# Pairwise sums of gathered rows on VectorE, written-out group loops, and a moved visit in a GNN kernel on one Trainium2 core

## The edit

Four edits:

1. **Pairwise sums.** DVE gets a function `add_pairs`. For each group it waits for the gathers of two tiles, adds the rows of both ends in place (one instruction of 128 x 512 fp32, both operands in SBUF), and the same for the other two tiles. It is called in DVE's `group(g)` for group g+1, behind `incidence(g - 1, 1)`. PE then waits for `pair_added` (once for two tiles) and transposes one block for each tile where it transposed two.
2. **Loops written out.** `run_groups` and SP's loop over the edge loads have no hardware loop any more.
3. **The general visit** is no longer between groups 61 and 62 on PE, but within group 62: behind `second_layer(62)`, `scatter(61, tile 0)` and `messages(62)`, and ahead of `first_layer(63)`. On DVE it stays behind group 61.
4. In group 62, `scatter(61, tile 0)` and `messages(62)` thereby come ahead of `first_layer(63)`.

```diff
+        pair_added = sem("pair_added")
...
         def run_groups(engine, group, start, after=None):
-            for g in range(start, 2):
-                group(g, g % 2, g // 2)
-            with engine.Fori(1, GROUPS // 2 - 2) as i:
-                for b in range(2):
-                    group(2 * i + b, b, i)
-            for g in range(GROUPS - 4, GROUPS + 1):
+            for g in range(start, GROUPS + 1):
                 group(g, g % 2, g // 2)
                 if after and g in after:
                     after[g]()
...
-            with sp.Fori(0, GROUPS // 2 - 1) as i:
+            for i in range(GROUPS // 2 - 1):
...
                 for t in range(GT):
-                    if k == 0:
-                        pe.wait_ge(ga_done[b][t], 16 * (n + 1))
-                        pe.wait_ge(gb_done[b][t], 16 * (n + 1))
-                    for end in range(2):
-                        mm = nc.tensor.matmul(z1t_bank[k][:, t * P:(t + 1) * P], got[:, b, t, end, part], ident[:, :],
-                                              start=False, stop=(end == 1), is_transpose=True, skip_group_check=True)
+                    if k == 0 and t % 2 == 0:
+                        pe.wait_ge(pair_added, 2 * g + (t // 2 + 1))
+                    mm = nc.tensor.matmul(z1t_bank[k][:, t * P:(t + 1) * P], got[:, b, t, 0, part], ident[:, :],
+                                          start=False, stop=True, is_transpose=True, skip_group_check=True)
...
+                more = isinstance(g, int) and g == LAST_W + 1
+                if more:
+                    scatter(g - 1, 1 - b, 0)
+                    messages(g)
+                    more_windows()
                 if nxt:
                     first_layer(g + 1, 1 - b, i + b, 0)
-                if past:
+                if past and not more:
                     scatter(g - 1, 1 - b, 0)
...
-                if now:
+                if now and not more:
                     messages(g)
...
-            run_groups(pe, group, FIRST + 1, {LAST_W: more_windows, LAST_W + 1: count_ends})
+            run_groups(pe, group, FIRST + 1, {LAST_W + 1: count_ends})
...
                 if past:
                     incidence(g - 1, 1)
+                if nxt:
+                    add_pairs(g + 1, 1 - b, i + b)
                 if makes:
                     one_hots(i + 2, tile0, b, (2,))
...
+            def add_pairs(g, b, n):
+                for half in range(2):
+                    tiles = slice(2 * half, 2 * half + 2)
+                    for t in (2 * half, 2 * half + 1):
+                        dve.wait_ge(ga_done[b][t], 16 * (n + 1))
+                        dve.wait_ge(gb_done[b][t], 16 * (n + 1))
+                    nc.vector.tensor_tensor(got[:, b, tiles, 0, :], got[:, b, tiles, 0, :], got[:, b, tiles, 1, :],
+                                            ALU.add).then_inc(pair_added, 1)
```

## The program it belongs to

```python
h = relu(layernorm(x))
# for every edge e = (src, dst):
z1 = concat([h[src], h[dst], edge_attr_64], axis=1) @ mW1 + mb1     # 320 -> 256
m  = relu(relu(z1) @ mW2 + mb2) @ mW3 + mb3                         # 256 -> 256 -> 128
summed = segment_sum(m, src) + segment_sum(m, dst)                  # onto the 1024 nodes
x = x + mlp3(concat([h, summed, attention(h)]))
# second layer: GCN with normalised adjacency counts, gelu, residual
```

## Baseline

| what | value |
|---|---|
| median of 3 runs | 864.43 us (861.62 to 865.44) |
| the profiled execution: its time | 866.98 us |
| the profiled execution: its span in the trace | 865.2 us |
| mean granted TensorE clock | 0.982 of full speed |
| PE busy | 829.7 us, 96% of the span |
| POOL busy | 565.3 us, 65% |
| DVE busy | 555.5 us, 64% |
| ACT busy | 493.8 us, 57% |
| HBM traffic | 89.36 MB moved by DMA, 103 GB/s mean |

### Profiler output for the unedited kernel

One profiled execution on the slowest core, in us unless ns is written; L12 is line 12 of the kernel. 1 busy time (PEld: TensorE's weight loads), 2 busy tenths in 40 slices (PEclk: granted clock), 3 DMA queues, 4 the chain that ended last, 5 costly groups with the idle time before them and its releaser, 6 DMA issues.

```text
span 865.2 us, 16743 instructions
## 1 busy us (share of the span) xinstructions
PE 829.7 (96%) x4774; PEld 659.5 (76%) x4774; DVE 555.5 (64%) x1321; ACT 493.8 (57%) x649; POOL 565.3 (65%) x532
## 2 busy tenths in 40 slices
PE   5968999999999999999999999999999999996988
PEld 3636887778888778888777888877888887785858
DVE  5736666676666666666666676666676666656543
ACT  3215666666666666666666666666656656662631
POOL 3077777777777777777777777777777777772000
PEclk9969999999999999999999999999999999997999
DMA  4234433333333333333333333333333333330000
GB/s 146 98 108 124 120 118 110 115 112 112 115 115 104 116 114 113 114 113 115 102 110 115 113 114 113 109 115 110 114 115 111 113 108 109 110 118 23 1 0 25
DMA packets 42258, 89.36 MB, mean 103 GB/s; under 512 B 11009, under 2 KB 17666, under 8 KB 42242
## 3 DMA queue, kind: packets, MB, share of 16 engines
q0 software_dynamic: 24576, 67.14, 25.3%
q1 hardware_dynamic: 17666, 22.03, 8.5%
HBM read 86.51 MB, written 2.62 MB: 103 GB/s over the span
## 4 chain that ended last, share of the span: by engine, by line
PE 91%; POOL 3%; DMA 2%; issue 2%; DVE 1%; ACT 1%; SPq 0%; DVEq 0%; POOLq 0%
PE bank L581 27%; PE bank L560 20%; PE bank L548 14%; PE bank L570 13%; PE bank L540 7%; PE bank L591 4%; PE bank L704 2%; POOL tab_sb L422 1%; POOL tab_sb L426 1%; DMA table_b<-tab_sb 1%; PE bank L663 1%; PE bank L500 1%; PE bank L503 0%; DMA b_row<-mb 0%; PE bank L671 0%
## 5 line engine op out<-in xcount | busy, mean ns | idle before, releaser
L422 POOL DMA_INDIRECT tab_sb<-table_a,ends_i x256 | 277.4, 1084 | 130.6 <-issue 69.5
L426 POOL DMA_INDIRECT tab_sb<-table_b,ends_i x256 | 277.8, 1085 | 78.0 <-issue 78.0
L916 DVE TENSOR_SCALAR inc<-dist,half_gap,times 128x1024 fp32r<-128x1024 f16 x256 | 209.6, 819 | 133.4 <-ACT dist L757 133.2
L757 ACT ACTIVATE dist<-iota_h,neg_mid 128x1024 f16<-128x1024 f16 x256 | 292.1, 1142 | 0.0
L751 ACT ACTIVATE h_sb<-bank,b_sb 128x512 f32<-128x512 f32 x128 | 87.4, 683 | 194.2 <-PE bank L560 194.2
L581 PE MATMUL bank<-inc,m_hi 128*128 128x512 f32 x512 | 170.0, 413 | 0.0
L548 PEld LDWEIGHTS bank<-ident,tab_sb 128*128 128x128 f32 x1024 | 116.2, 142 | 67.9 <-issue 59.3
L581 PE MATMUL bank<-inc,m_lo 128*128 128x512 f32 x512 | 159.8, 394 | 0.0
L900 DVE SCALAR_TENSOR_TENSOR h_lo<-bank,h_hi 128x512 fp32r<-128x512 f32 x128 | 88.0, 687 | 101.7 <-ACT h_hi L745 101.7
L548 PE MATMUL bank<-ident,tab_sb 128*128 128x128 f32 x1024 | 139.5, 280 | 8.4 <-DMA tab_sb<-table_b,ends_i 8.4
L745 ACT ACTIVATE h_hi<-bank 128x512 fp32r<-128x512 f32 x128 | 76.5, 598 | 103.2 <-PE bank L548 98.5
(11 more groups left out here) (169 smaller groups left out, 538.9 us busy)
## 6 DMA issues: line engine op xcount, KB each, us to landing
e_raw<-edge_attr_t SPq DMA_DIRECT2D x128, 128.0 KB
tab_sb<-table_a,ends_i POOLq DMA_INDIRECT x256, 2.8
tab_sb<-table_b,ends_i POOLq DMA_INDIRECT x256, 2.9
table_a<-tab_sb SPq DMA_DIRECT2D x1, 1024.0 KB, 4.6
table_b<-tab_sb SPq DMA_DIRECT2D x1, 1024.0 KB, 7.7
x_sb<-x SPq DMA_DIRECT2D x1, 512.0 KB, 4.4
w_sb<-mW SPq DMA_DIRECT2D x2, 256.0 KB, 3.6
out<-oh_key SPq DMA_DIRECT2D x4, 128.0 KB, 1.8
```

What stands on the lines that cost most here:

```text
L422: nc.gpsimd.indirect_dma_start(got[:, b, t, 0, :], None, table_a, bass.IndirectOffsetOnAxis(ap=ends_i[:, 0, tile:tile + 1], axis=0),).then ...
L426: nc.gpsimd.indirect_dma_start(got[:, b, t, 1, :], None, table_b, bass.IndirectOffsetOnAxis(ap=ends_i[:, 1, tile:tile + 1], axis=0),).then ...
L757: nc.scalar.activation(dist[:, t, :], iota_h[:, :], ACT.Abs, bias=neg_mid[:, bass.ds(g * GT + t, 1)]).then_inc(dist_ready, 1)
L916: nc.vector.tensor_scalar(inc[:, t, :], dist[:, t, :], half_gap[:, tile], times[:, tile], ALU.is_equal, ALU.mult).then_inc(inc_ready, 1)
```

## On the chip

Run time went down by 5.7%.

The changed kernel takes 816.17 us, the median of 9 runs (812.45 to 819.02), against 865.4 us for the kernel before (10 runs): a ratio of 0.9433 with an interval of 0.9409 to 0.9458. It is 5.7% faster. The forecast was 825 us, from 806 to 848.

A forecast was written before the change was run, and what follows sets the result against it. The prediction took PE to bound the kernel before, at 11.70 us a group. Gains of 36.4 us up to group 62 and 4.8 at the visit took 866.98 to 825.8; the forecast was 825 us, range 806 to 848.

The forecast's parts named there:

- The bound moves to POOL: In the 64 groups, POOL's gathers set the pace in place of PE, which waits 0.3 us a group.
- PE's own floor, 10.84 us: PE alone would need 10.84 us a group: 11.70 less 0.855 for half the transposes.
- The adds on DVE: Two adds a group on DVE, 0.69 us each, 1.3 for both, cost nothing if the gathers have landed.
- The adds on POOL: nothing: DVE's adds were taken to lengthen POOL's gathers by nothing, with 0.3 us a group kept for the range.
- The second rival: The adds delay POOL's gathers a little, 0.2 to 0.35 us a group: 837 to 846 us, chance 0.19.
- the fourth: Rival: the adds shut POOL's gathers out, 1.3 us a group, pace 12.4: 905 us, chance 0.07.
- POOL's pace, 11.1 us: Eight gathers of 1.39 us each with the gap make 11.1 us a group on POOL.
- The loops: nothing: Writing out the group loops was costed at nothing, since PE has no gap between pairs of groups.
- The visit: Group 62 with the moved visit takes about 17.1 us where it took 21.9: 4.8 us gained.
- The sum: 36.4 us up to group 62 plus 4.8 for the visit, 41.2 in all, off 866.98 gives 825.8 us.
- The Trainium skill's rule: Two statements on DVE's adds: contention with GpSimd reads (slower rival), or no stall of descriptor writing (used in the sum).

The follow-up runs named there:

- e6: The changed kernel without the gather of the dst rows of each group's last tile, seven gathers a group: 804.8 us.
- e8: e4 with the adds ahead of the `incidence` that they followed on DVE: 823.3 us.
- e3: The kernel before with the pairwise adds alone; hardware loops and the visit's old place stay: 849.2 us.
- e4: The changed kernel without 3 of the 4 PE transposes of the second half in each group: 843.3 us.
- e5: e4 without the adds; PE waits for the gathers itself and the dst rows are left out of the sum: 826.9 us.
- e12: The changed kernel with the adds one place later on DVE, behind the third one-hot pair: 856.5 us.
- e2: The kernel before with the group loops written out and nothing else changed: 864.4 us, ratio 0.9995.
- e11: The changed kernel with the hardware loop kept on DVE alone: 817.4 us.
- e9: The changed kernel with the general visit back between groups 61 and 62: 819.6 us.
- e13: The changed kernel with the hardware loops kept on PE, ACT and SP, written out on DVE: 816.9 us.

## Review

### Why the prediction was right, and where not

**The bound moves to POOL.** Right. POOL has no wait for PE left, one gather fewer gains, fewer transposes do not.

**PE's own floor, 10.84 us.** Right: 10.82 in e6.

**The adds on DVE.** The duration was right (0.687 us for 0.69), and so was the order of waits: gather, add, PE.

**The adds on POOL: nothing.** This step missed, though the changed kernel's own total does not show it. I judged the adds by the rows nearest in type and length, 0.69 us instructions with one operand in PSUM. They are of another kind: in no profile does a gather that meets such an instruction alone take over 0.96 us, also when the instruction started first, while an add, with both operands in SBUF, took one to 1.30 us by itself (e8) and to 2.0 to 2.1 behind an `incidence` (e3, e4). The gathers of 0.95 us beside an add are those that start ahead of it. The price ran from nothing (e8 against e5) over 0.2 us a group (e4 against e5) to a pace 0.7 us above the changed kernel's in e12's place. The second rival had the size of 0.2, and the fourth the mechanism but not how often it happens: it is luck of the phase that the changed kernel has so few of the long holds.

**POOL's pace, 11.1 us.** Mis-sized: the gathers of groups 2 to 62 took 11.0 us a group, 5.7 us less in all. PE thus had to wait 0.1 us a group (10.94 against 10.84), not 0.3. I took before's mean as a property of the gathers, but it is a property of how they fall beside DVE's instructions. Over the kernels in which POOL set the pace it went from 10.89 to 11.66 us, with the same gathers and for the most part the same DVE instructions. At 61 groups that is 47 us, as much as the whole gain.

**The loops: nothing.** This step missed. Alone it is exact (e2). With the adds, loops on all engines cost 30 us. I costed the edits one by one and added them up.

**The visit.** Right: 17.4 us for the 17.1 laid out, with the three waits in their places, the last one smaller (0.29 us for about 1).

**The sum.** Against its own time the forecast was 825.8 us and the execution took 815.9. Group 2's gathers start at 61.18 for 63.98: 2.8 us; the pace 5.7; group 62 takes 0.3 more; the tail from the count of ends takes 814.2 - 760.0 = 54.2 for 55.7: 1.5 us. These make 9.7 of the 9.9. The 2.8 us do not come from the edits. All fourteen kernels prepare the tables in the same way, and in their profiles the first gather of all starts at 40.7 us in the changed kernel, at 39.7 and 40.6 in e11 and e4, and at 43.5 to 43.9 in the other eleven. The difference begins on PE at 23.9 us, where the first matmul of one row-bias pair takes 0.58 us in before and 0.38 in the changed kernel. Why is not shown: the rows give a granted clock of 1.00 from 24 to 30 us in both. From before and the changed kernel, in this order:

```profile
23.88 0.58 PE L503 MATMUL bank<-b_hi,one_r 1*128 1x256 f32 x1
```
```profile
23.90 0.38 PE L499 MATMUL bank<-b_hi,one_r 1*128 1x256 f32 x1
```

**The Trainium skill's rule.** By "SBUF — State Buffer", section "Who interferes with whom", a tensor_tensor with both inputs in SBUF contends with GpSimd's reads, while a tensor_scalar can enter a mode that takes both ports and shuts GpSimd out for the whole instruction. The traces agree with both: a gather behind the start of an `incidence` took 1.43 us (rows 7), one behind the start of an add 1.30 (e8), and both ended 0.82 us behind that instruction. The sum in the prediction went by the other statement of that section, that a tensor_tensor did not stall GpSimd's descriptor writing; for these gathers the measured 1.30 us decides against it.

**What stays open.** The end of a held gather is known once the DVE instruction that holds it is; which gathers meet one is not forecast by anything here. Why the good phase is stable in some programs (changed, e9, e11, e13: 10.89 to 10.94) and another one in others (e3, e4, e12) was not shown. The good ones lie within 0.1 us of PE's floor, which may tie DVE's instructions to PE's rhythm and not to the gathers' landing; that is only argued. No version faster than the changed kernel with the full computation was found.

### What to carry to other kernels

When one engine's work is taken away and the next engine is within a few per cent, find out what sets that next engine's pace before counting the gain: here the mean time of a gather was made up of 0.95 us of its own and a part that depends on which VectorE instructions are running when it starts, and on how much of them is left. In such a place edits do not add up (1, 9 and 16 us alone, 49 together), an edit with no cost alone can be worth 30 us beside another, and less work for an engine off the bound can make the kernel slower; so measure the combination, and take the cover's pace as a range over orders, not as one number. The chain of waits named the new bound at once, where the shares of busy time still named the old one.

### What the runs showed of the hardware that was not expected

A gather (indirect DMA of 128 rows of 1 KB) occupies POOL for 0.95 us beside an idle DVE. If it starts within a tensor_scalar (`incidence`, 0.81 us) or within a tensor_tensor with both inputs in SBUF (the add, 0.69 us), it ends 0.82 us behind the end of that instruction: 1.43 us when it started 0.2 us behind the first, 1.30 us when it started 0.2 us behind the second, and 2.0 to 2.1 us when it started 0.1 to 0.2 us behind a tensor_scalar that a tensor_tensor followed directly. A tensor_tensor that starts 0.4 us behind the gather leaves it at 0.95, and so does, in either order, a DVE instruction of 0.69 us with one input in PSUM. Three transposes fewer on PE in each group made the kernel 27 us slower (816.2 to 843.3): POOL's gathers alone grew by 0.47 us a group.
